# Two-layer transformer on one core: waits moved to their uses, the second MLP placed later, and the second half's quads moved by three query blocks

**Profiler page.** One profiled execution on the slowest core, in us unless ns is written; L12 is line 12 of the kernel. 1 busy time (PEld: TensorE's weight loads), 2 busy tenths in 40 slices (PEclk: granted clock), 3 DMA queues, 4 the chain that ended last, 5 costly groups with the idle time before them and its releaser, 6 DMA issues. The chain is left out here.

```text
span 2539.6 us, 67400 instructions
## 1 busy us (share of the span) xinstructions
PE 2275.7 (90%) x25220; PEld 1758.0 (69%) x25220; DVE 1809.6 (71%) x6019; ACT 1306.8 (51%) x2642; POOL 502.4 (20%) x694
## 2 busy tenths in 40 slices
PE   6999999999999999999976888998889978798998
PEld 5877777777787777778764555554557666687776
DVE  6677877777877778787766677778775447454677
ACT  4454555445544555445523566665566643454443
POOL 1000000000000000000001111011367127774451
PEclk9999999999999999999988899999899999899999
DMA  3000000000000000000100000000036561777311
GB/s 103 25 29 2 29 29 29 2 29 29 29 24 7 29 29 29 2 29 29 40 6 1 5 9 10 10 1 10 23 106 191 159 184 57 212 217 211 91 53 28
DMA packets 167564, 135.85 MB, mean 53 GB/s; under 512 B 18752, under 2 KB 156608, under 8 KB 165696
## 3 DMA queue, kind: packets, MB, share of 16 engines
q1 hardware_dynamic: 150928, 104.88, 14.3%
q0 software_dynamic: 12288, 25.19, 3.3%
q10 hardware_dynamic: 4016, 1.38, 0.2%
HBM read 91.54 MB, written 58.72 MB: 59 GB/s over the span
## 5 line engine op out<-in xcount | busy, mean ns | idle before, releaser
L1586 DVE TENSOR_REDUCE b_MX<-bank 128x1 f32<-128x512 f32 (+3 forms) x304 | 194.4, 655 | 76.1 <-PE bank L1729 42.8
L1325 ACT ACTIVATE b_PTb<-bank,b_scal 128x512 f32<-128x512 f32 x288 | 185.8, 689 | 91.9 <-PE bank L1757 50.1
L355 ACT ACTIVATE tmp<-bank 128x512 f32<-128x512 f32 x256 | 161.0, 650 | 126.1 <-PE bank L742 126.0
L380 ACT ACTIVATE region<-bank 128x512 f32<-128x512 f32 x128 | 77.3, 604 | 247.5 <-PE bank L807 247.5
L1228 POOL DMA_INDIRECT sorted_in<-region,b_POS x192 | 185.6, 967 | 57.7 <-issue 56.8
L317 POOL TENSOR_TENSOR hlo<-hT,hhi 128x512 fp32r<-128x512 f32 x16 | 20.4, 1275 | 814.6 <-ACTq L346 814.6
L1356 ACT ACTIVATE b_Pb<-bank,b_nb 128x512 f32<-128x512 f32 x128 | 86.9, 683 | 175.5 <-DVE b_nb L1648 173.4
L605 DVE TENSOR_TENSOR PT<-bank,mask 128x512 f32<-128x512 f32 x256 | 163.8, 681 | 17.7 <-PE bank L769 17.7
L769 PE MATMUL bank<-QT,region 64*128 64x128 f32 x2048 | 149.4, 285 | 1.3 <-DVE PT L605 1.3
L1333 ACT ACTIVATE region<-bank,region 65x128 f32<-65x128 f32 x288 | 81.3, 360 | 132.2 <-PE bank L1836 132.2
L769 PEld LDWEIGHTS bank<-QT,region 64*128 64x128 f32 x2048 | 124.8, 188 | 33.7 <-issue 28.5
(11 more groups left out here) (254 smaller groups left out, 5835.6 us busy)
## 6 DMA issues: line engine op xcount, KB each, us to landing
region<-c_leaves SPq DMA_DIRECT2D x288, 97.0 KB
sorted_in<-c_zero SPq DMA_DIRECT2D x96, 192.0 KB, 3.3
region<-sorted_in SPq DMA_DIRECT2D x72, 256.0 KB, 3.8
sorted_out<-region SPq DMA_DIRECT2D x72, 256.0 KB
xl<-L_attn_x SPq DMA_DIRECT2D x16, 256.0 KB, 3.2
x_mid<-region SPq DMA_DIRECT2D x16, 256.0 KB, 2.8
b_X<-x_mid SPq DMA_DIRECT2D x8, 512.0 KB, 3.6
out<-b_O SPq DMA_DIRECT2D x16, 256.0 KB, 2.6
```

The source lines that it names most:

```text
L355: act.activation(tmp[:, n % NE, :], ps[:, :], ACT.Exp).then_inc(exp_ready, 1)
L1325: freed(st, act.activation(PTb[:, n % NPT, :], full(act, st)[:, :], ACT.Exp, scale=scal[:, 2:3]))
L1586: freed(st, dve.tensor_reduce(mine[:, part, h:h + heads], ps, AX.X, ALU.max))
```

**Timings so far.**

- median of 3 runs: 2539.01 us (2536.52 to 2540.21)
- the profiled execution: its time, its span: 2541.36 us, 2539.6 us
- PE, DVE, ACT, POOL busy: 90%, 71%, 51%, 20% of the span
- span 1340 to 1350 us: PE, DVE busy; granted clock: 5.15, 7.25 of 10 us; 0.66
- span 1390 to 1400 us: PE, DVE busy; granted clock: 3.81, 9.70 of 10 us; 0.68
- span 1460 to 1480 us: PE, DVE busy; granted clock: 20.00, 14.26 of 20 us; 1.00
- span 2150 to 2200 us: PE, POOL busy; granted clock: 27.59, 37.81 of 50 us; 0.76
- span 2300 to 2350 us: PE, POOL busy; granted clock: 42.41, 19.27 of 50 us; 0.93

**Computes.**

```python
# layer 0
x = _layernorm(x + L0_attn(x))   # causal linear attention, 16 heads of 64, phi = elu+1, in tiles of 256; then a gelu MLP (Wf1, Wf2): the first MLP
x = _layernorm(x + L0_ffn(x))    # layernorm, ternary w1 + b1, gelu, layernorm, ternary w2 + b2: the second MLP
# layer 1
x = _layernorm(x + L1_attn(x))   # rmsnorm; q, k l2-normed; causal softmax, 4 heads of 32, 2 kv heads; x + gate * out @ Wo
x = _layernorm(x + L1_ffn(x))    # below

def _fff(x, ...):                # for each of the trees q, k, v
    for _ in range(4):           # route each token down a binary tree to one of 16 leaves
        cur = 2 * cur + 1 + (dot(x, node_w[cur]) + node_b[cur] >= 0)
    hidden = relu(x @ w1[leaf] + b1[leaf])          # 64 wide
    return hidden @ w2[leaf] + b2[leaf]
out = softmax(q @ k.T / sqrt(128)) @ v              # over the 1024 tokens of a sequence
```

**Modification.** Three things are done. (1) At the start of phase B TensorE, ScalarE and VectorE no longer wait for all weights and prepared constants; TensorE waits for the weights at the first `qkv` and for the constants at the first `m`, VectorE at the first `nd`. VectorE runs the norm of sequence 0 (`norm_front(0)`) first and its memsets and copies of constants after that. (2) The tail's first MLP is spread over some ticks (`f1`, `f2`), and the second MLP (`x3T`, `w1`, `hT`, `w2`) moves from ticks -8 to 1 to ticks 1 to 14. (3) The quads of the second half: those of the first tree begin at block 15 in place of 12, three a block and not two; those of the second at 21 in place of 20, three a block; those of the third are left at 27.

```diff
@@ -987,9 +987,9 @@
         at(base + 35, ("rk", b))
         if b % PER == PER - 1:
             at(base + 37, ("ct", b // PER))
-    when = {"wo": -24, "x2T": -16, "f1": -16, "f2": -13, "x3T": -8, "w1": -7, "hT": -1, "w2": 1}
+    when = {"wo": -24, "x2T": -16, "f1": -15, "f2": -12, "x3T": 1, "w1": 2, "hT": 12, "w2": 14}
     for st in tail.steps:
-        at(when[st[0]], ("z",) + st)
+        at(when[st[0]] + (st[1] // 2 if st[0] in ("f1", "w1") else 0), ("z",) + st)
 
     def quads(first, end):
 
@@ -1011,7 +1011,7 @@
     beside = {}
     for k in range(NT):
         sts = quads((NT + k) * QUADS, (NT + k + 1) * QUADS)
-        J, pace = ((12, 2), (20, 2), (27, 3))[k]
+        J, pace = ((15, 3), (21, 3), (27, 3))[k]
         beside.setdefault(J - 1, []).append(("pre", NT + k))
         for n, of in enumerate(sts):
             beside.setdefault(J + n // pace, []).extend(of)
@@ -1276,7 +1276,6 @@
             act.activation(scal[:, 2:3], scal[:, 1:2], ACT.Exp).then_inc(act_step, 1)
             act.wait_ge(act_step, 1)
             act.activation(scal[:, 3:4], scal[:, 2:3], ACT.Copy, scale=-1.0).then_inc(pre_ready, 1)
-            act.wait_ge(zeroed, 4)
             for st in steps:
                 kind = st[0]
                 if kind == "z":
@@ -1555,14 +1554,14 @@
                 while any(name == tag for name, _ in queue):
                     weave(1)
 
-            for n in range(2):
-                dve.memset(KST[96:96 + NH, n, :, :].bitcast(F32), 1.0).then_inc(zeroed, 1)
+            for _ in norm_front(0):
+                pass
             dve.wait_ge(w_loaded, 16 * len(loads))
             for dst, src in ((causal[:, :], wide_causal), (causalT[:, :], wide_causalT), (upper[:, :], wide_upper), (identb[:, :], ident[:, :])):
                 dve.tensor_copy(dst, src).then_inc(pre_ready, 1)
             dve.tensor_scalar(thr[:, :], thr[:, :], -1.0, None, ALU.mult).then_inc(pre_ready, 1)
-            dve.wait_ge(pre_ready, PREPARED)
-            dve.wait_ge(zeroed, 4)
+            for n in range(2):
+                dve.memset(KST[96:96 + NH, n, :, :].bitcast(F32), 1.0).then_inc(zeroed, 1)
             one, _, weaving = tail.dve(dve, first_tail)
             for st in steps:
                 kind = st[0]
@@ -1570,7 +1569,7 @@
                     one(st[1:])
                     if st[1] in ("wo", "f2", "w1", "w2"):
                         queue.append((("z", st[1]), weaving[0]))
-                elif kind == "nf":
+                elif kind == "nf" and st[1]:
                     queue.append((("nf", st[1]), norm_front(st[1])))
                 elif kind == "xs":
                     finish("nf", st[1])
@@ -1618,6 +1617,8 @@
                     if b == PER:
                         finish("st", 0)
                     ps = full(dve, st)[:, 0:NC * KN].rearrange("p (c n) -> p c n", c=NC)
+                    if b == 0:
+                        dve.wait_ge(pre_ready, PREPARED)
                     freed(st, dve.tensor_tensor(Dm[:, :, :].rearrange("p (c k) l -> p c (k l)", c=NC), ps, thr[:, :].unsqueeze(1).broadcast_to([P, NC, KN]), ALU.is_ge))
                     evacuated(dve, st)
                     queue.append((("rt", b), routing(b)))
@@ -1672,10 +1673,6 @@
 
         @block.tensor
         def _(pe):
-            pe.wait_ge(w_loaded, 16 * len(loads))
-            pe.wait_ge(pre_ready, PREPARED)
-            pe.wait_ge(zeroed, 4)
-
             def take(name):
                 k = gb.slot[name][0]
                 pe.wait_ge(drained[k], gb.free(name, 0))
@@ -1699,6 +1696,8 @@
                     fill(st, ins)
                 elif kind == "qkv":
                     _, b, r = st
+                    if b + r == 0:
+                        pe.wait_ge(w_loaded, 16 * len(loads))
                     evacuated(pe, ("xT", b, r // 2))
                     ps = take(st)
                     for c in range(2):
@@ -1721,6 +1720,9 @@
                 elif kind == "m":
                     _, b, j, n = st
                     _, first, width, h, heads = maxima(j)[n]
+                    if b + j + n == 0:
+                        pe.wait_ge(pre_ready, PREPARED)
+                        pe.wait_ge(zeroed, 4)
                     evacuated(pe, ("qt", b, j))
                     evacuated(pe, ("kt", b, j // 2))
                     ps = take(st)
```

**Forecast.** Between the layers, chains through VectorE and not TensorE's work were taken to bound the kernel: 5 + 7 + 6 + 4 = 22 us, quads zero, some 3 us lost to the clock, net 19 us; 2520 us predicted, range 2507 to 2532.

**After the run.** Faster: a run takes 0.82% less time than it did.

| | before | after |
|---|---|---|
| median of 3 runs | 2539.01 us | 2517.57 us (2517.21 to 2521.41) |
| ratio of the times, 95% interval | | 0.9918 [0.9905, 0.9932] |
| span of the profiled execution | 2539.6 us | 2515.4 us |
| start of the second layer's part (GpSimd's first memset) | 1322.95 | 1321.65 |

The kernel is 21.4 us (0.8%) faster. These are the first lines of the page of after; the busy times and their shares of the span hardly differ from those of before.

A forecast was written before the change was run, and what follows sets the result against it.

The forecast's parts named there:

- Waits at their uses: Start of the second layer's part: TensorE's output projection can begin at about 1323, not 1328.20; 5 us gained.
- The norm of sequence 0 under the projection: Between the layers: batch 0's norm runs beneath the 9.29 us output projection, so the 7.3 us wait of the transposes goes.
- The second MLP's input: Between the layers: the second MLP behind the first scores removes the 6.1 us wait for its normalised input.
- 6 + 4: Second MLP's move: 6 us from the wait for its input, 4 us from batch 1's norm.
- Sequence 1's norm: Between the layers: one layernorm less ahead of batch 1's norm on VectorE saves 4 of TensorE's 10.1 us wait.
- The clock: Second half: TensorE comes out of a longer pause at a lower clock; some 3 us lost.
- The quads: Second half: the move hides most of an 18.1 us wait, but TensorE idles for the last tree's rows instead; zero.
- block 27: Last tree's query block, not moved: TensorE would stand idle there until GpSimd's last scatter lands, 2304.30 + 3.51 us.

**Why the prediction was right, and where some of its steps were not.**

**The outcome.** The prediction was 2520 us, 19 us faster, and the kernel took 2517.57, 21.4 us faster. The main cause is as it said: at the start of the second layer's part TensorE waited in turn for VectorE's memsets, for sequence 0's norm and for the second MLP's layernorm, and the change takes these three waits away. Between the start of that part and the first normalisation of sequence 1's attention output (the mark) the whole change saves 20.0 us (166.6 to 146.5). Without the quads' part the kernel's time was 0.9930 [0.9914, 0.9947] of before, with the quads' part alone 0.9995 [0.9985, 1.0006], with all 0.9918 [0.9905, 0.9932].

That the sum came out so near is in part luck. It credited the second MLP's move with 10 us, which moved alone gave 5.3 at the mark; it took off 3 us for a lower clock, which did not come; and it left out what did come, 4.4 us less busy time of TensorE between the layers.

**Waits at their uses, said 5 us.** With these alone the mark came 4.5 us earlier. TensorE's output projection started 0.04 us after the part's start and no longer 5.25 us. The size was read from two starts in the chain; the projection uses none of the constants that it had waited for.

**The norm of sequence 0 under the projection, said 7 us.** Putting it first gave a further 7.4 us (162.1 to 154.7). VectorE's chain (statistics, ten steps of the inverse root, then ScalarE's scaling) used to begin when the projection ended, and TensorE stood still for it; now the transposes begin at 1330.30 as the projection ends. The size came from subtracting the longest wait from the sum of two. The 1345.97 that the prediction gives as their old start is that of the second four; the first began at 1344.80, 7.3 us behind the projection.

**The second MLP's input, said 6 us.** The 6.1 us wait did go. But 3.7 us came back among sequence 0's scores, where TensorE waits for VectorE to empty a bank of row maxima, and 1.7 us are new at the first MLP's input. Moved alone, the MLPs brought the mark 5.3 us forward, where 6 + 4 had been counted. The first MLP has no part in it: with its steps at their old places and all else changed the mark stood at 145.5 us.

**Sequence 1's norm, said 4 of 10.1 us: this step failed.** The wait is 10.4 us after the change, and 9.1 with the same steps between the layers and the quads as before, so 1 us of it went at most. The prediction took a layernorm out of VectorE's way and forgot what else stands there. Before, the second of the second MLP's two layernorms ended right ahead of this norm; after, the first MLP's does, whose small steps are woven between twenty row maxima. The timeline of VectorE after the change shows it (lines between 1361 and 1371 us):

```profile
1361.62 0.69 DVE L1585 TENSOR_REDUCE b_MX<-bank 128x1 f32<-128x512 f32 x1
...
1362.49 0.68 DVE L1585 TENSOR_REDUCE b_MX<-bank 128x1 f32<-128x512 f32 x1
...
1369.11 0.59 DVE L470 TENSOR_SCALAR region<-region 128x128 f32<-128x128 f32 x2
1369.62 0.68 DVE L1585 TENSOR_REDUCE b_MX<-bank 128x1 f32<-128x512 f32 x1
1370.22 0.47 DVE L1386 BATCH_NORM_STATS2 b_bst<-b_X 128x6 f32<-128x128 f32 x2
```

A row maximum of about 0.68 us comes every 0.87 us, and every 1.1 us towards the end, with two steps of the first MLP's norm (L470 are its last) in between. Sequence 1's statistics begin at 1370.22, when that is over, and the transposes wait for them until 1377.12. VectorE is busy 9.79 of 10 us from 1360 to 1370 us. In both kernels the norm begins some 3.5 us after TensorE has run out of other work (3.8 before, 3.5 after), and it and the scaling take the rest of the wait. Whether the maxima or the first MLP's norm hold it up more was not tried.

**The clock, said 3 us lost: this failed too, in sign.** The prediction saw the clock only behind a long pause in the second half. It paid between the layers: up to the mark TensorE's busy time fell from 126.1 to 121.7 us for the same work, the granted clock rose from 0.85 to 0.90. Sequence 0's transposes took 421 ns each in the median before, behind 7.3 us of idle time and at a granted clock of 0.50 (1.2 GHz), and 272 ns after, straight behind the projection and at 1.00 (2.4 GHz). Sequence 1's, which stand behind the wait that stayed, took 421 ns at 0.50 in both. The Trainium skill, page "TensorE: Matmul & The Clock Gate", Part 1, says the same of the two levels: an array that has idled runs at 1.2 GHz, and at 2.4 GHz once it has been kept busy. The trace agrees, with 0.50 behind the idle time and 1.00 behind the work. The clock is also the likely reason why the two parts together give 20.4 us at the mark and alone 11.8 and 5.3: with one of them the busy time stays at 126.1 and 125.9 us, with both it is 121.7 to 122.3 in three executions. That the clock, and not something else, is the 3 us more was read from the busy times, not tried by itself.

**The quads, said zero.** Right in size for the quads alone; beside the other parts up to some 5 us stay open (2517.57 us with their move, 2522.56 without, intervals that overlap). From the first gather of GpSimd's chain in the second half to its last scatter are 221.9 us before and 221.1 us after, and the last tree's quads start on what it delivers. The 18.1 us wait of TensorE at block 12 was a symptom: TensorE was ahead of GpSimd, and with the wait gone alone the time stayed. But the prediction put the idle time at block 27, and there it failed: it went to block 14, where gathered rows of sequence 2 are needed, 23.7 us, in the quads' part alone 23.6. In the queue of GpSimd that gather stands behind the first tree's scatter; with the quads gone from blocks 12 to 14, TensorE came to it earlier and waited. At block 27 both kernels wait a few us at most. How far the second half could shrink with less work on GpSimd was not tried.

One reading note: GpSimd's scatters show as 0.96 us each, but the rows of the last one landed 2.48 us after its start, and quads wait for the landing. The Trainium skill, page "Perfetto Trace Analysis", section "DMA Instruction — SWDGE (GPSIMD)", says that the end which the profiler gives such an instruction is that of its descriptors and not of the data; the trace agrees with it, 0.96 beside 2.48 us.

**What was left over.** The gains in median of the single parts (16.9 us for waits and norm, 8.8 us for the MLPs) are 5.1 and 3.5 us larger than those at the mark (11.8 and 5.3). Part of it is the difference between executions: over the same stretch, steps that the change doesn't touch took 151.93 us at a granted clock of 0.90 and 149.00 at 0.93 in two profiles. From the mark to the end the profiled executions took 1050.1 us before, 1049.5 with the MLPs alone and 1043.6 with waits and norm alone, though the steps there are the same. Whether an earlier start also makes the later, faster clock likelier stays open.

**What to carry to other kernels.**

Between two stages, look for the first work that each engine could do with what it already has: a wait for all prepared constants at a stage's head cost 4.5 us, and a norm that began behind a matrix product in place of under it 7.4 us. When an engine's small chains share a queue, count everything that stands ahead of a chain before you credit a move: one layernorm less gave at most 1 us for a norm that then stood behind another one, woven between twenty row maxima. A long wait on the busiest engine can be worth nothing if another engine sets the pace: here moving the work that waited 18.1 us away only moved the wait to the next thing which that engine delivers, 23.6 us.

**What was not expected of the hardware.**

Less idle time went with a second gain of a quarter of the first: 16.9 us less idle and 4.4 us less busy for the same matmuls, the granted clock going from 0.85 to 0.90. And the granted clock over a stretch of steady, unchanged work differed between executions, 0.90 and 0.93, which moved 152 us of work by 3 us.
